# Order of the row reciprocal and of the latitude products in a spherical-convolution block; group scale written straight to its table

**Profile.** How to read it: one execution, slowest core, us unless ns; L and a number is a source line. 1 busy time by engine, 2 the same in 40 slices (tenths; PEclk the granted TensorE clock), 3 DMA queues, 4 the chain that set the end, 5 groups by cost and what they waited for, 6 DMA issues and landing times.

```text
span 937.7 us, 19937 instructions
## 1 busy us (share of the span) xinstructions
PE 775.2 (83%) x7766; PEld 542.0 (58%) x7766; DVE 583.3 (62%) x1765; ACT 415.7 (44%) x602; POOL 431.7 (46%) x423
## 2 busy tenths in 40 slices
PE   0678889888988965565459999999999999999984
PEld 0567778777887744444335565655556565554541
DVE  5997888778501634332307676767777676776663
ACT  0454454444520321111104566555555655556562
POOL 1686777677710000000003656556565655656565
PEclk9878898889965988777569999999999999999997
DMA  9488898788978999999662667685866777585532
GB/s 358 146 269 254 288 304 253 247 282 318 317 280 339 362 418 420 419 419 420 253 172 90 220 227 251 231 262 205 287 228 216 259 253 246 200 291 202 185 129 91
DMA packets 126291, 248.76 MB, mean 265 GB/s; under 512 B 8054, under 2 KB 82934, under 8 KB 114806
## 3 DMA queue, kind: packets, MB, share of 16 engines
q1 hardware_dynamic: 124150, 243.16, 73.1%
q10 hardware_dynamic: 2048, 4.33, 1.2%
HBM read 176.03 MB, written 71.43 MB: 264 GB/s over the span
## 4 chain that ended last, share of the span: by engine, by line
POOL 28%; issue 19%; DMA 17%; PE 17%; DVE 16%; SPq 4%; ACT 1%; POOLq 0%; DVEq 0%; ACTq 0%
POOL arena L488 15%; POOL l_r L480 11%; DMA arena<-in_w_spec 10%; DVE ln_st L968 7%; DVE gn_st L919 6%; PE ps L550 5%; DMA extra<-spec_y 3%; PE ps L534 3%; PE ps L516 3%; PE ps L603 2%; PE ps L657 1%; DMA arena<-in_x 1%; SPq L358 1%; DMA arena<-spec_x 1%; POOL arena L453 1%
## 5 line engine op out<-in xcount | busy, mean ns | idle before, releaser
L480 POOL TENSOR_TENSOR l_r<-l_w,minus_half 128x8 f32<-128x8 f32 x64 | 105.4, 1647 | 409.3 <-DVE l_w L960 409.3
L488 POOL TENSOR_TENSOR arena<-arena 128x1024 f32<-128x1024 f32 x64 | 151.8, 2372 | 6.8 <-ACT arena L873 6.8
L851 ACT ACTIVATE arena<-ps,gn_cur 128x1024 f32<-128x1024 f32 x64 | 71.3, 1115 | 169.7 <-PE ps L678 169.7
L673 PE MATMUL ps<-arena,skip_s 128*128 128x512 f32 x256 | 124.7, 611 | 13.4 <-DMA arena<-spec_x 8.4
L968 DVE BATCH_NORM_STATS2 ln_st<-ps 128x6 f32<-128x128 f32 x512 | 107.4, 279 | 41.4 <-PE ps L516 41.4
L1062 DVE TENSOR_TENSOR arena<-ps,arena 128x1024 f32<-128x1024 f32 x64 | 78.4, 1224 | 85.3 <-PE ps L719 85.3
L603 PE MATMUL ps<-arena,extra 128*16 128x128 f32 x2048 | 83.2, 324 | 49.3 <-DMA arena<-in_w_spec 47.3
L764 ACT ACTIVATE extra<-ps 128x512 f32<-128x512 f32 x128 | 76.3, 596 | 85.3 <-DVE ln_st L968 85.3
L1074 DVE BATCH_NORM_STATS2 l_st<-ps 128x6 f32<-128x128 f32 x512 | 107.6, 283 | 7.6 <-PE ps L691 5.8
L603 PEld LDWEIGHTS ps<-arena,extra 128*16 128x16 f32 x2048 | 69.8, 115 | 64.5 <-DMA arena<-in_w_spec 51.7
L534 PE MATMUL ps<-extra,arena 128*64 128x128 f32 x1024 | 79.7, 304 | 25.2 <-POOL arena L453 25.2
(11 more groups left out here) (70 smaller groups left out, 1090.3 us busy)
## 6 DMA issues: line engine op xcount, KB each, us to landing
arena<-in_x SPq DMA_DIRECT2D x64, 1024.0 KB, 6.1
arena<-in_w_spec SPq DMA_DIRECT2D x14, 4224.0 KB
out_dram<-arena SPq DMA_DIRECT2D x64, 512.0 KB, 3.3
spec_x<-arena SPq DMA_DIRECT2D x128, 128.0 KB, 3.1
spec_x<-arena SPq DMA_DIRECT2D x64, 256.0 KB, 2.6
arena<-spec_x SPq DMA_DIRECT2D x32, 512.0 KB, 7.0
arena<-spec_x SPq DMA_DIRECT2D x8, 1024.0 KB
extra<-spec_x SPq DMA_DIRECT2D x8, 1024.0 KB
```

The source lines that it names most:

```text
L480: nc.gpsimd.tensor_tensor(l2_r[i % 2][:, :], l2_w[i % 2][:, 3, :], minus_half[:, :], ALU.pow)\
L488: nc.gpsimd.tensor_tensor(ob[i % 2], r2[i % 2], xb[:, k * STEP:(k + 1) * STEP], ALU.add)\
L673: nc.tensor.matmul(banks(e, 1), skip_s[:, :], lats[:, e, :, :], start=True, stop=False)
```

**Starting point.**

| | us |
|---|---|
| median of 3 runs | 942.28 (941.09 to 942.82) |
| profiled execution, its own time | 939.53 |
| its span | 937.7 |
| busy in the span: TensorE, VectorE, GpSimd, ScalarE | 775.2, 583.3, 431.7, 415.7 |
| chain that ended last, by engine | POOL 28%, issue 19%, DMA 17%, PE 17%, DVE 16% |
| mean granted TensorE clock | 0.896 |

**Computes.**

```python
def _gn(v, G=32, eps=1e-05):            # group norm over 4 channels x all pixels
    ...
def _ln_ch(x, g, b, eps=1e-05):         # norm over the channels of each pixel
    mu = jnp.mean(x, axis=1, keepdims=True)
    var = jnp.mean((x - mu) ** 2, axis=1, keepdims=True)
    ...
def _sht(x):
    xf = jnp.fft.rfft(x, axis=-1) * (2.0 * np.pi / NLON)
    return jnp.einsum('bckm,mlk->bclm', xf, _PCT_FWD)

def _L0_conv_ref(x, ...):
    y = _ln_ch(x, ln1_g, ln1_b)
    xf = _sht(y)
    yf = jnp.einsum('bihw,oihw->bohw', xf[:, :, :MH, :MW], w)   # complex weights, 32 x 32 modes
    y = _isht(jnp.pad(yf, ...)) + _conv1x1(x, skip_w, skip_b)
    y = _gelu(y)
    z = _ln_ch(y, ln2_g, ln2_b)
    z = _conv1x1(_gelu(_conv1x1(z, fc1_w, fc1_b)), fc2_w, fc2_b)
    return _gelu(y + z)

x = x + _L0_conv_ref(_gn(x), ...)
```

**Change tried.** The reciprocal of a pair's row deviations is taken between the two halves of the even step's statistics, where it stood behind both. On TensorE the latitude products of steps 7, 1, 3 and 5 go ahead of the step's longitude products, where they stood behind them. The group scale and bias are written straight into the table gn_tab; the small tile gn_ab, its copy into the table and that copy's semaphore are gone.

```diff
--- before.py
+++ after.py
@@ -134,7 +134,6 @@
         gn_av = [sb(f"gn_av{s}", 2) for s in range(2)]
         gn_var = [sb(f"gn_var{s}", 2) for s in range(2)]
         gn_std = [sb(f"gn_std{s}", 1) for s in range(2)]
-        gn_ab = [sb(f"gn_ab{s}", 2) for s in range(2)]
         gn_tab = sb("gn_tab", 2 * B)
         ln_st = [sb(f"ln_st{t}", 2 * BATCH * 6).ap().rearrange("p (t k) -> p t k", k=6) for t in range(2)]
         ln_w = [sb(f"ln_w{t}", 5 * 2 * BATCH).ap().rearrange("p (k t) -> p k t", k=5) for t in range(2)]
@@ -166,7 +165,6 @@
         s_gstd = sem("s_gstd")
         s_gr = sem("s_gr")
         s_gab = sem("s_gab")
-        s_gtab = sem("s_gtab")
         s_turn_d = sem("s_turn_d")
         s_turn_p = sem("s_turn_p")
         s_xg = sem("s_xg")
@@ -423,9 +421,10 @@
             nc.gpsimd.memset(quarter[:, :], C / 4.0).then_inc(s_eps, 1)
             pool.wait_ge(s_eps, 3)
 
-            def group_norm(h, k):
+            def group_norm(x, h, k):
                 part = xa[h][:, k * BATCH * LON:(k + 1) * BATCH * LON]
-                nc.gpsimd.tensor_scalar(part, part, gn_ab[h][:, 0:1], gn_ab[h][:, 1:2], ALU.mult, ALU.add)\
+                nc.gpsimd.tensor_scalar(part, part, gn_tab[:, 2 * x:2 * x + 1], gn_tab[:, 2 * x + 1:2 * x + 2],
+                                        ALU.mult, ALU.add)\
                     .then_inc(s_xg, 1)
 
             def row_variance(a, e):
@@ -462,16 +461,16 @@
                         row_variance(a, (r // 2 - 1) % 2)
                     if on(r + 1):
                         if r < BATCHES - 1:
-                            group_norm(h, r + 1)
+                            group_norm(s, h, r + 1)
                         else:
                             pool.wait_ge(s_gab, s + 2)
                             pool.sem_inc(s_turn_p, 1)
-                            group_norm(1 - h, 0)
+                            group_norm(s + 1, 1 - h, 0)
                     if on(r - 2):
                         scaled_table(s * BATCHES + r - 2, a, r)
 
             pool.wait_ge(s_gab, 1)
-            group_norm(0, 0)
+            group_norm(0, 0, 0)
             pool.wait_ge(s_const, CONST)
             over_samples(pool, forward)
 
@@ -561,8 +560,6 @@
                         if on(-2, True):
                             pe.wait_ge(s_xe, 2 * s - 2)
                         group_average(s + 1, 1 - h)
-                    if on(r - LAG):
-                        longitudes(s * BATCHES + r - LAG, r - LAG)
                     if r == 7 and on(-1, True):
                         if on(1, True):
                             pe.wait_ge(s_gcp, s + 2)
@@ -571,6 +568,8 @@
                     if r in (1, 3, 5) and on(-2, True):
                         for i in range(2):
                             latitudes(s - 2, h, r + 1 + i)
+                    if on(r - LAG):
+                        longitudes(s * BATCHES + r - LAG, r - LAG)
 
             group_average(0, 0)
             pe.wait_ge(s_const, CONST)
@@ -579,7 +578,7 @@
 
             pe.wait_ge(s_xe, 2 * B)
             pe.wait_ge(s_f1s, 1)
-            pe.wait_ge(s_gtab, B)
+            pe.wait_ge(s_gab, B)
             nc.tensor.matmul(banks(6, 1)[:, 0:HID], c_center[:, :], fc1_s[:, :], start=True, stop=True)
             nc.tensor.matmul(banks(7, 1)[:, 0:1], c_fc1[:, :], ln2_b, start=True, stop=True)
 
@@ -941,12 +940,10 @@
 
             def group_scale(x, h):
                 dve.wait_ge(s_gstd, x + 1)
-                nc.vector.reciprocal(gn_ab[h][:, 0:1], gn_std[h][:, :]).then_inc(s_gr, 1)
+                a, b = gn_tab[:, 2 * x:2 * x + 1], gn_tab[:, 2 * x + 1:2 * x + 2]
+                nc.vector.reciprocal(a, gn_std[h][:, :]).then_inc(s_gr, 1)
                 dve.wait_ge(s_gr, x + 1)
-                nc.vector.tensor_scalar(gn_ab[h][:, 1:2], gn_av[h][:, 0:1], gn_ab[h][:, 0:1], -1.0, ALU.mult, ALU.mult)\
-                    .then_inc(s_gab, 1)
-                dve.wait_ge(s_gab, x + 1)
-                nc.vector.tensor_copy(gn_tab[:, bass.ts(x, 2)], gn_ab[h][:, :]).then_inc(s_gtab, 1)
+                nc.vector.tensor_scalar(b, gn_av[h][:, 0:1], a, -1.0, ALU.mult, ALU.mult).then_inc(s_gab, 1)
 
             def variance(st, w, bias, c_sum, c_sq, c_var, n):
 
@@ -979,12 +976,12 @@
                     n = s * BATCHES + r
                     if on(r):
                         row_sums(n, r, 0)
+                    if r % 2 == 0 and on(r - 2):
+                        row_scale(s * (BATCHES // 2) + r // 2 - 1, (r // 2 - 1) % 2)
                     if on(r):
                         row_sums(n, r, 1)
                     if r == 6 and on(1, True):
                         group_variance(s + 1, 1 - h)
-                    if r % 2 == 0 and on(r - 2):
-                        row_scale(s * (BATCHES // 2) + r // 2 - 1, (r // 2 - 1) % 2)
                     if r == 6 and on(1, True):
                         group_scale(s + 1, 1 - h)
                     if r < len(STATS) and on(1, True):
```

**Predicted.** It took VectorE's waits, 39.1 us over the forward stage or 5.1 us a sample, to bound the gain. Its terms, 5 x 3.5 + 2 x 1.5 - 3, gave some 17 us and so 926 us, 80% range 916 to 938.

**Outcome.** The edit saved 1.7% of the run time.

| | before | after |
|---|---|---|
| median of 4 runs, us | 942.55 (941.09 to 945.97) | 927.33 (925.57 to 929.39) |
| ratio after / before | | 0.9834, 95% interval 0.9801 to 0.9868 |
| profiled execution, its own time | 939.53 | 927.62 |
| its span | 937.7 | 925.8 |
| mean granted TensorE clock | 0.896 | 0.906 |

The kernel is 15.2 us faster by the medians. The two profiled spans differ by 11.9 us, since the profiled execution of the kernel before (939.53 us) was 3 us quicker than its median; what follows is a ledger of those 11.9 us.

What follows compares the result with a forecast made beforehand.

Steps and rivals of the forecast that it cites:

- the drain: After the last sample: longitude products stand behind latitude products that wait for a transfer, giving 2 to 3 us back.
- The mechanism: Seam between samples: latitude products fill TensorE's 1.99 us gap, reciprocal some 0.8 us sooner; 3.5 us a sample.
- The bound: Forward stage: VectorE's waits at the seam between samples, 39.1 us in all, 5.1 us a sample, limit the gain.
- The outcome that I feared most: Turned waves, needed 3 us earlier, are late and block TensorE: 1 us a sample, 3 in drain, 949 us; slower 0.04.
- the order: Seam between samples: latitude products moved into TensorE's 1.99 us gap start the next transposes 1.9 us earlier.
- the clock term: Seam between samples: if the gap made TensorE's clock fall, three groups win back up to 2.5 us.
- The last samples: Last two samples of the forward stage: DMA engines busy 0.95 of the time, so only 1.5 us gained in each.

**Why the time came close while several terms were off.**

The prediction was 926 us; the kernel takes 927.3 us. Its sum was: 3.5 us in each of five samples (1.9 us from products moved into a gap of TensorE, which leaves 1.6 us for a clock that would stay up), 1.5 us in each of the last two for a busy memory side, 3 us given back in the drain, some 17 us in all. The profiles show 11.9 us, the medians 15.2 us. The mechanism was the right one, but that the total came so close is in part luck. Up to the last transposes the sum has 20.5 us and the profiles 15.1 us, with too much for the samples and too little for the last stretch. The kernel before has its median 3 us above its profiled execution, and only so do the two medians lie 15.2 us apart. Term by term:

**The bound was read rightly.** The stretch between two samples, not the steps inside one, set the period. VectorE is busy 25 us of each sample before and after, and the period went from 30.75 us to between 27.9 and 29.6 us. Removing the 0.50 us copy alone gave a ratio of 0.9983 (0.9947 to 1.002): off the chain, as said. The outcome that I feared most, turned results that arrive late in every sample, did not come: up to the last transposes TensorE waits for no load.

**The main cause is TensorE's clock at that seam, and it was sized too small against the order.** In the kernel before, TensorE stands 1.99 us (once 2.17 us) for the scaled table in step 7 of every sample from the second on, and some 4 us after that wait began (from about 139 us on, in the sample that starts at 132 us) its granted clock is 0.50, its 1.2 GHz level, for over 6 us; eight transposes then take 1.97 us instead of 1.09. The rows of the kernel before (a group at the high level, timeline; the stretches ahead of and behind the low one, windows with the columns as above; over the 4.9 us between them the clock is 0.50):

```profile
131.48 1.09 PE L516 MATMUL ps<-c_ident,arena 128*128 128x128 f32 x8
```

```profile
136.70:140.40 3.70, 3.67 (x49) 3.47 (x49) 1.58 (x8) 1.80 (x4) 3.47 (x8) 0.78 1.05 322
145.30:150.00 4.70, 4.70 (x64) 4.17 (x65) 3.38 (x13) 2.56 (x6) 3.70 (x8) 0.96 0.88 241
```

With the old order kept and twelve useless transposes put into that wait, a sample at a clock of 1.00 took 28.22 us instead of 30.75: 2.5 us for the level alone. Where the clock fell all the same, that kernel took 31.38 us for a sample; as a whole it had a ratio of 0.9846 (0.9803 to 0.989). With a part of the real change, the reciprocal alone or the latitude products alone, samples at 1.00 took 27.18 and 27.29 us: another 1.0 us for the order. I had put 1.9 us of the 3.5 on the order and so only 1.6 us on the clock, though I allowed it up to 2.5. The sum of 3.5 us (30.75 - 27.2) was that of a sample in which the clock holds.

**The step that failed is the condition in front of the clock term.** I wrote that the clock comes back if it fell because of the gap, and then counted its 1.6 us in every one of the five samples, with nothing off for the case that it still falls. With both parts the 1.99 us gap is gone, yet in the profile the clock falls at most seams; at the one near 127 us it does so after waits of 0.78 us for the group norm and 0.55 us for a copy of VectorE. Where it fell just ahead of the latitude products, they took 3.26 us instead of 1.96; the next sample's transposes, which I had 1.9 us sooner by the order, then came as late after the group aggregate as before (8.15 us against 8.32), and the sample took 29.54 us; where less of the seam was hit, 27.95 us. The first of the six periods between group aggregates gained nothing (its seam has no latitude products), the other five gained 10.8 us together, on average 2.2 us each instead of 3.5. With four extra transposes in each of the two short waits of the seam, and as many ahead of the transposes of the other odd steps, the clock stayed at 1.00, all samples took 27.63 us, and the kernel 923.8 us (ratio 0.9767, 0.9725 to 0.981).

**The two parts overlap almost wholly.** The reciprocal alone: ratio 0.979 (0.974 to 0.984). The latitude products alone: 0.9782 (0.9741 to 0.9824). All three parts: 0.9834 (0.9801 to 0.9868), measured on other runs of the kernel before. By the intervals these cannot be ordered; they show no added gain from having both. Either one takes the 1.99 us wait away or cuts it to 0.87 us. Why the second then adds nothing is not shown: in the profiles it is the kernel with both whose clock falls more often.

**The last samples were sized too small.** I allowed them 1.5 us each because the DMA engines were busy 0.95 of the time. The sixth period gained 1.2 us, with a clock that still fell (0.88), but from the last aggregate to the last transposes it was another 4.5 us (32.0 us before, 27.6 us after). No engine waited there for a transfer. A busy share of 0.95 was no bound as long as what was awaited came in time.

**The drain gave back 3.6 us, as said (3 us), but mostly for another reason.** I had blamed the longitude products that now stand behind latitude products waiting for a transfer. Putting the old order back in steps 1, 3 and 5 shortened the drain, from the last transposes to the next stage's first product, by 0.8 us only (40.6 to 39.8 us; 37.0 before). What goes with the rest is how early the drain starts. With twelve transposes at the seam and nothing reordered, the last transposes come 8.3 us sooner than before and the drain takes 39.4 us; with the reciprocal alone 17.7 us sooner and 40.0 us; with the latitude products alone 21.0 us sooner and 42.1 us. Between 236 and 282 us ScalarE and TensorE together wait for transfers 7.8 us in the kernel before, 10.4, 10.4 and 12.2 us in these three, and 11.9 us in the kernel after. In the kernel after it is the turned load: it was issued at 239.9 us and landed 11.5 us later (9.7 before), with the DMA engines busy all that time; TensorE waits 4.38 us for it, against 0.36 us before. That the transfers are what binds the drain is argued from these waits; no run changed a transfer alone. The Trainium skill, "DMA: Bandwidth & Descriptors", section "Queues, rings and completion order", says that each DMA engine consumes descriptors in ring order; that fits the trace, where weight pieces started at 232.3, 235.7 and 238.9 us stand ahead of the load, but no row shows that it waited for them.

On the clock, the Trainium skill, "TensorE: Matmul & The Clock Gate", section "A second HAM failure mode: psum-queue depth-cycling", tells of a kernel whose TensorE idles briefly and often between groups and so swings between its two levels. This trace agrees as far as it goes: in the sample that starts at 132 us no wait at the seam is longer than 2 us, TensorE is busy 27.4 of 30.75 us, and the level still swings once a sample.

What stays open: why the clock holds through every seam from 102 us on with the reciprocal alone (waits of 0.54, 0.87 and 0.84 us there) and from 71 us on with the latitude products alone (0.78, 0.44 and 1.36 us), and falls with both parts (0.78 and 0.55 us). The length of the waits does not sort these cases. Each kernel's clock was seen by stretch in one profile, and which seams are hit may differ from run to run. The kernel before itself spreads: of 19 runs on one chip the eleven quickest (939.6 to 945.5 us) had a mean clock of 0.893 to 0.900, and the eight slowest (946.9 to 953.2 us) one of 0.882 to 0.890. But the mean over a whole kernel is a weak guide: with the latitude products alone four executions of 924.6 to 925.9 us had 0.906 to 0.917, and the one at 0.917 was the slowest. The cause of the clock's fall is shown only so far: work in the waits keeps it up in more samples, or in all.

**What to carry to other kernels.**

When a stage repeats a wait of TensorE of a microsecond or two, look at the granted clock of the groups behind it before costing the wait: here, in samples that kept or lost it, the level was worth 2.5 us and the order 1.0 us. To tell the two apart, fill the wait with work that nobody reads and change nothing else. And a gain upstream of a transfer is kept only if the transfer can start and land earlier too.

**What was unexpected in the hardware's behaviour.**

- TensorE at 89% busy (27.4 of 30.75 us) still fell to its low level for over 6 us in every sample from the second on. Twelve transposes (1.51 us) in its longest wait kept the level up in some samples, and four in each short wait of the changed kernel in all.
- A kernel with more work on TensorE was not slower for it: 923.8 us with the filler, ratio 0.9767 (0.9725 to 0.981).
- With the reciprocal alone moved, one program ran a sample in 31.03 us and the next four in 27.18 us each. VectorE, ScalarE and GpSimd did the same work in both to within 0.3 us; what differed was the granted clock (0.83 and 1.00) and with it TensorE's busy time (28.3 and 24.5 us).
